# Two unread bf16 matmuls in front of each of 16 recall steps, in place of one burst of five

**Profiler page.** How to read it: one execution, slowest core, us unless ns; L and a number is a source line. 1 busy time by engine, 2 the same in 40 slices (tenths; PEclk the granted TensorE clock), 3 DMA queues, 4 the chain that set the end, 5 groups by cost and what they waited for, 6 DMA issues and landing times.

```text
span 217.8 us, 4167 instructions
## 1 busy us (share of the span) xinstructions
PE 181.0 (83%) x1319; PEld 129.1 (59%) x1326; DVE 153.8 (71%) x464; ACT 105.9 (49%) x287; POOL 72.9 (33%) x103
## 2 busy tenths in 40 slices
PE   0198869789789996997897897995999997988894
PEld 0134547646345543663585666974898986756674
DVE  6244697795449989697857789899935997657342
ACT  2002535762676265244354985869225744265621
POOL 4788834302085069340024110002020553535000
PEclk9999988965999998899999999999656999599999
DMA  3551107900000000132323332001323003210012
GB/s 88 138 155 22 24 5 271 331 20 0 0 3 2 0 5 0 42 103 99 122 99 119 115 107 74 0 3 48 118 99 123 2 24 120 98 53 3 0 27 72
DMA packets 15317, 14.88 MB, mean 68 GB/s; under 512 B 5456, under 2 KB 14400, under 8 KB 15168
## 3 DMA queue, kind: packets, MB, share of 16 engines
q1 hardware_dynamic: 14784, 14.10, 19.9%
q0 software_dynamic: 512, 0.53, 1.4%
HBM read 5.70 MB, written 0.52 MB: 29 GB/s over the span
## 4 chain that ended last, share of the span: by engine, by line
PE 45%; DVE 26%; POOL 9%; issue 9%; ACT 7%; DMA 2%; DVEq 0%; POOLq 0%; ACTq 0%
PE psum L1291 10%; PE psum L1260 5%; POOL h L526 5%; PE psum L923 4%; PE psum L1052 3%; POOL rstd L501 3%; DVE hid L1593 3%; PE psum L1373 2%; DVE bn L1488 2%; DVE norm L1497 2%; DVE norm L1803 2%; PE psum L1083 2%; DVE norm L1593 2%; PE psum L1151 2%; ACT norm L642 2%
## 5 line engine op out<-in xcount | busy, mean ns | idle before, releaser
L923 PE MATMUL psum<-one_hot 128*128 128x512 bf16 x91 | 27.4, 432 | 5.5 <-issue 4.8
L1291 PE MATMUL psum<-hid,level_s 128*128 128x64 f32 x192 | 26.3, 296 | 1.6 <-issue 0.8
L1291 PEld LDWEIGHTS psum<-hid,level_s 128*128 128x128 f32 x192 | 25.2, 211 | 3.2 <-issue 1.5
L501 POOL TENSOR_TENSOR rstd<-var,consts 128x4 f32<-128x4 f32 x20 | 21.0, 1049 | 1.7
L1052 PE MATMUL psum<-norm,early 64*128 64x256 f32 x128 | 20.5, 444 | 1.0 <-ACT norm L687 1.0
L498 POOL TENSOR_SCALAR var<-mv 128x4 f32<-128x4 f32 x16 | 3.2, 198 | 50.7 <-DVE mv L1491 50.2
L923 PEld LDWEIGHTS psum<-one_hot 128*128 128x128 bf16 x98 | 10.2, 112 | 16.3 <-issue 10.0
L610 ACT ACTIVATE norm<-psum 128x256 f32<-128x256 f32 x8 | 3.1, 383 | 33.0 <-PE psum L947 33.0
L526 POOL DMA_INDIRECT h<-in_table,tok_sb x16 | 15.7, 982 | 6.8 <-issue 4.1
L1052 PEld LDWEIGHTS psum<-norm,early 64*128 64x128 f32 x128 | 12.6, 210 | 7.4 <-issue 3.1
L687 ACT ACTIVATE hid<-psum,hidw 128x512 f32<-128x512 f32 x22 | 13.8, 686 | 5.7 <-PE psum L1052 5.7
(11 more groups left out here) (195 smaller groups left out, 407.9 us busy)
## 6 DMA issues: line engine op xcount, KB each, us to landing
slots_a<-routed SPq DMA_DIRECT2D x32, 128.0 KB, 2.0
routed<-in_routed SPq DMA_DIRECT2D x1, 2048.0 KB, 8.8
early<-routed SPq DMA_DIRECT2D x16, 128.0 KB, 2.0
level_s<-routed SPq DMA_DIRECT2D x12, 128.0 KB, 2.0
consts<-in_consts SPq DMA_DIRECT2D x1, 896.0 KB, 11.4
early<-in_first SPq DMA_DIRECT2D x2, 256.0 KB, 3.9
gone<-routed SPq DMA_DIRECT2D x4, 128.0 KB, 2.0
out<-work SPq DMA_DIRECT2D x4, 128.0 KB, 2.0
```

Of the source, the lines that this page charges most:

```text
L501: nc.gpsimd.tensor_tensor(rstd[:, n, seqs], var[:, n, seqs], consts[:, C_POW:C_POW + BQ], ALU.pow).then_inc(done, 1)
L923: nc.tensor.matmul(psum[:, bank, :], one_hot[:, 0:P], one_hot[:, 0:4 * P], start=True, stop=True)
L1291: last = nc.tensor.matmul(psum[:, u_bank(k), j * C + b * P + s * D: j * C + b * P + (s + 1) * D], level_s[:, q % 2, lv, w:w + P], rhs, sta ...
```

**Starting point.**

| what | value |
|---|---|
| median time, 3 runs | 225.04 us (219.6 to 227.54) |
| the profiled execution's own time | 221.11 us |
| its span | 217.8 us |
| mean granted TensorE clock, share of full | 0.914 |
| TensorE busy | 181.0 us, 83% of the span |
| VectorE busy | 153.8 us, 71% |
| ScalarE busy | 105.9 us, 49% |
| all unread matmuls (L923) | 27.4 us of busy time |
| the recurrence with its first scores | about 123 to 188 us of the span |

**Computes.**

```
def step(carry, inp):
    M, n, m = carry
    qt, kt, vt, li, lf, op = inp
    m_next = jnp.maximum(lf + m, li)
    i_s = jnp.exp(li - m_next)
    f_s = jnp.exp(lf + m - m_next)
    M = f_s[:, :, None] * M + i_s[:, :, None] * (vt[:, :, None] * kt[:, None, :])
    n = f_s * n + i_s * kt
    h_raw = jnp.einsum('bij,bj->bi', M, qt)
    denom = jnp.maximum(jnp.abs(jnp.einsum('bi,bi->b', n, qt))[:, None], 1e-06)
    h = jax.nn.sigmoid(op) * (h_raw / denom)
    return ((M, n, m_next), h)
```

**Change tried.** Every recall step first waits until its PSUM bank is free, then issues two unread matmuls into that bank, and only then waits for its inputs. The burst of five in front of step 1 of the last quarter goes. The waits themselves are the same ones, those for the bank moved ahead of those for the inputs. In all 32 unread matmuls come in and 5 go out.

```diff
             def recall(q, n):
                 k = 4 * q + n
+                if k >= 4:
+                    pe.wait_ge(u_read, k - 3)
+                elif k >= 2:
+                    pe.wait_ge(u_read, k - 1)
+                if k == 6:
+                    pe.wait_ge(decay_t, Q)
+                if k == 7:
+                    pe.wait_ge(rden_ok, 1)
+                stir(u_bank(k), 2)
                 if n == 0:
                     pe.wait_ge(pieces_ok, q + 1)
                 if n == 1:
...
                     pe.wait_ge(vg_ok, 3 * q + n + 1)
                 else:
                     pe.wait_ge(vi_ok, q + 1)
-                if k >= 4:
-                    pe.wait_ge(u_read, k - 3)
-                elif k >= 2:
-                    pe.wait_ge(u_read, k - 1)
-                if k == 6:
-                    pe.wait_ge(decay_t, Q)
-                if k == 7:
-                    pe.wait_ge(rden_ok, 1)
                 for lv in range(2 * n, min(2 * n + 2, LEVELS)):
...
             for n in range(4):
-                if n == 1:
-                    pe.wait_ge(u_read, 4 * 2 + 2)
-                    stir(u_bank(4 * 3 + 1), 5)
                 recall(3, n)
```

**After the run.** The edit cost 2.6% of the run time.

The changed kernel takes 224.26 us in the median of 10 executions (222.52 to 225.21). The ratio is 1.026, with an interval of 1.020 to 1.031: 2.6% slower. In a later set on one chip the medians were 225.06 and 219.00 us.

What follows compares the result with a forecast made beforehand. The prediction took TensorE and VectorE in turn to bound the recurrence. Pairs costing 4.9 us against 6 us gained by the clock made it 1 to 2 us faster: 223.5 us, range 217.5 to 230.5.

Steps and rivals of the forecast that it cites:

- The price of the pairs: Unread matmul pairs on TensorE's path in the recurrence, 0.44 us each at full clock, would cost 4.9 us in sum.
- pairs beside the path: Pairs before steps 0 and 1 of the second quarter and 0 to 2 of the last: beside VectorE's chain or in waits.
- The gain by the clock: In two slow stretches of the recurrence, 12 of 20 us at half clock would be recovered, gaining 6 us.
- the stretch from 154 us: Slow stretch of about 13 us, TensorE on the path nearly throughout; added dense work should bring the clock back sooner.
- the one from 184 us: Second slow stretch, 184 to 191 us, some 7 us long, counted in the 20 us of which 12 would be recovered.
- The rate: In the recurrence's slow stretches, 12 us at half clock recovered were counted as 6 us gained.
- The rival named in the prediction: Neither clock fall prevented or shortened; pairs cost double in slow stretches, 6 us, total 231 us; slower by over 2%: 0.29.

**Why the prediction was wrong in its direction, and what held.**

**The main cause.** The pairs cost time on TensorE's path, and the clock did not pay it back: with the burst of five gone it was at half for longer than before. On one chip the kernel before took 219.0 us, the changed kernel 225.1, and the changed kernel with the burst of five put back in front of step 1 of the last quarter 219.9. Those three more matmuls go with 5.2 us, most of the loss of 6.1, and with a mean granted clock of 0.945 in the median against 0.906. On another chip, with the burst taken out of the kernel before and no pairs put in, the median was 219.8 us against 219.0. So in the medians the burst's loss alone costs about 1 us, the pairs with the burst kept 1 to 1.5, and both together 6.

How the 6.1 us divide is an estimate. The median time at half clock (twice the missing share of the clock, times the span) went from 34.2 to 42.1 us, which at the rate of 0.39 worked out below is 3.1 us. The other 3.0 us are the pairs at equal clock. The one execution of the changed kernel at 0.914 is near that: it took 223.56 us, where the kernel before took 220.04 and 220.54 at the same clock on the same chip.

The 5.2 us may be too much for the burst. In the two executions profiled, 6.8 us apart in their spans, 2.5 us lie ahead of the first recall step, in code that is the same in both, where one had the clock at half for 17.1 us and the other for 10.2. The other 4.3 us lie in the recurrence and behind it. Whether the executions that were not profiled divide in the same way is not known.

**The price of the pairs (4.9 us forecast) held for the single pair, and was the upper end for the sum.** At full clock a recall step of the third quarter came every 2.65 us without pairs in front of the steps and every 3.08 with them, 0.43 us for a pair. The Trainium skill, "TensorE: Matmul & The Clock Gate", section "Wait — 56ns, not 53.3ns?", gives about 216 ns from start to start for matmuls of 512 columns at the higher clock; the trace agrees with 0.43 us for two. In all: with pairs and burst, five executions at a granted clock of 0.945 took 218.98 to 220.61 us, on average 219.9; the one of the kernel before at 0.944 on the same chip took 215.33. That is 4.6 us at equal clock. Other pairs of equal clock give less: 3.0 and 3.5 us at 0.914, as above, and 2.0 at 0.952 (216.90 us with pairs and burst, 214.87 and 214.97 before, on different chips). The mean clock does not say where in the kernel the half clock fell, so the price is known only as 2 to 5 us. That pairs beside the path are nearly free was right too: with pairs only there, and the burst gone, an execution at 0.942 took 216.49 us where the kernel before took 215.58 at 0.944.

**The gain by the clock failed (12 of 20 us at half clock taken as recovered, 6 us).** The forecast looked at the stretch from 154 us and let the one from 184 us shrink with it. In the profiled executions the first did shrink, from 13.7 to 6.8 us, but the second grew from 6.8 to 20.5, and reached over the start of the second mixture of experts, so that the part behind the recurrence, to which nothing was added, took 33.2 us in place of 30.1. A second profiled execution of the changed kernel had 10.2 and 17.1 us. The sum had no term at all for the burst that goes. By time alone it fills a wait; what it did was to help keep the clock. The wait in front of step 1 of the last quarter was idle for 1.15 us with the pair in it and for 0.51 us with the burst.

**The pairs did not shorten the first stretch each time.** With pairs and burst it was 17.1 and 13.7 us long in two profiled executions, against 13.7 before; what went in both was the whole of the second. All ten executions with pairs and burst had a mean clock of 0.938 or more. With one of the two missing, the second stretch came in every trace: the burst with pairs only in the first three quarters left the clock at half from 184 to 197 us, and pairs in the last quarter without the burst left it at half from 180 to 194. But neither is needed in every execution, as the mean clocks show: 4 of 24 executions of the kernel before had 0.944 or more, and one of 4 with pairs beside the path and no burst had 0.942.

**The rate.** The forecast gave 0.5 us back for each microsecond at half clock. Over 24 executions of the kernel before on two chips, a straight line through span against time at half clock has a slope of 0.39 (0.43 and 0.35 by chip). That other engines are on the path for part of such a stretch would explain it; this was not tested. By the slope the 10.3 us less at half clock that pairs and burst brought (23.9 against 34.2 in the median) are worth 4.0 us, just short of the pairs' price of 4.6; measured was 0.9 us slower.

**The rival named in the prediction came true in part.** It said that the falls are neither prevented nor shortened, for 6 us and 231 us. The loss was 4.6 us in the first set of executions and 6.1 in the later one, but by another way: of the profiled stretches one got shorter and the other three times as long. The time of 231 us was too high because it started from the median of the first three executions, 225.04 us, which ten brought to 219.66. For the same reason the forecast of 223.5 us lies close to the measured 224.26 by luck: a start 5.4 us too high made up for a change of the wrong sign.

**Open.** Why the clock holds through the last quarter was not isolated. The idle time in front of step 1 does not foretell it: it was 2.08 us with neither burst nor pairs, 1.16 and 1.15 in the changed kernel, 1.16 with pairs only beside the path, 0.89 with the burst and pairs only in the first three quarters, 0.84 before and 0.51 with pairs and burst (twice), and the half-clock stretch that followed was 17.1, 20.5 and 17.1, 13.7, 13.7, 6.8 and 0 us. Only that the least idle time goes with no stretch is plain. That it is this idle time that counts, and not the matmuls of the other waits or the point at which the execution stood, is argued and not shown.

**What to carry to other kernels.**

Unread matmuls are worth what they do to the clock, less what they take on TensorE's own path. Put them where TensorE waits for another engine, and try to fill that wait: here five held the clock where two did not. Do not spread them over steps that follow each other without a wait, where each costs its full length. Before a burst is removed as idle filler, look at the granted clock of the 20 us behind it, also in code that the change does not touch, and take the time before from enough executions: here three put it 5.4 us too high.

**What the runs showed of the hardware.**

- TensorE's clock had two levels, and a high busy share did not bring the higher one back at once: in the kernel before it was busy for all of the window from 160 to 165 us at 0.50, 1.2 GHz. The Trainium skill, "TensorE: Matmul & The Clock Gate", section on the HAM clock gate, has it that the lower clock is the default and activity releases it. The fall of the clock behind the idle times and its stay with the burst agree with that; that it stayed low while TensorE was busy for 13.37 of the 13.5 us from 154 to 167.5 does not, and there the measurement decides.
- The same program ran at mean clocks from 0.893 to 0.952, and its time went with it: 225.65 us at 0.893, 219.06 at 0.921, 214.87 at 0.952, on one chip. With pairs and burst, 5 of 6 executions had 0.945.
- The half clock reached past the code that was changed: in the changed kernel it lasted until 201 us, 12 us behind the first matmul of the second mixture of experts.
- Equal code did not have equal clocks: up to the first recall matmul, where all the kernels run the same instructions but for the first pair, the time at half clock was between 6.8 and 17.1 us in eight profiled executions.
